# Edge stage of a graph transformer: the first columns of the sums are weighted on ScalarE, the one-hot comparison reads PSUM

### What does this kernel compute?

```python
k, q, v = (typed_linear(x, ntype, W).reshape(n, H, HS) for W in (Wk, Wq, Wv))
k_j, q_i, v_j = (k[src], q[dst], v[src])
kw = rel_apply(k_j, etype, Watt)
a = (kw * q_i).sum(-1) * pri[:, etype].T / SQRT_D
amax = jax.ops.segment_max(a, dst, num_segments=n)
ex = jnp.exp(a - amax[dst])
den = jax.ops.segment_sum(ex, dst, num_segments=n)
alpha = ex / (den[dst] + 1e-16)
m = rel_apply(v_j, etype, Wmsg)
agg = jax.ops.segment_sum(alpha[..., None] * m, dst, num_segments=n)
out = jax.nn.silu(typed_linear(agg.reshape(n, HID), ntype, Wa))
...
```

### What was edited?

Four things change in the edge stage. `gained` is made by ScalarE, with one small activation per tile that reads column 0 of the sums, where VectorE made four tiles' worth in one operation; VectorE then does nothing for `old`. The comparison by edge reads the row of numbers 0 to 127 from PSUM (`row_ps`, in the bank of `alpha_ps` and `scale_ps`, filled once per stage) where it read it from SBUF, and waits for the scale of the batch before. The scans read the table of flags itself, so that ScalarE makes no copy (`seam`) of it. The wait on the flags is moved to the scan that uses `same`.

```diff
@@ buffers
-        seam = sb("seam", [GH, P + 1], BF16)
...
-        alpha_ps, scale_ps = ps_b[:, 0:GH], ps_b[:, P:P + 2 * G]
+        alpha_ps, scale_ps, row_ps = ps_b[:, 0:GH], ps_b[:, P:P + 2 * G], ps_b[:, 2 * P:3 * P]
@@ VectorE
                 def one_hot_by_edge(b):
                     at, n = FIRST[b], SIZES[b]
+                    if b >= 1:
+                        dve.wait_ge(s["scale_sb"], b)
                     if b >= 2:
                         dve.wait_ge(s["sums"], GROUP[b - 1])
                     v.tensor_tensor(hot[b % 2][:, 0:n, :], tab["rank"][:, at:at + n].rearrange("p (g o) -> p g o", o=1).to_broadcast([P, n, P]),
-                                    c["row"][:, :].rearrange("p (o r) -> p o r", o=1).to_broadcast([P, n, P]), ALU.is_equal).then_inc(s["hot"], 1)
+                                    row_ps.rearrange("p (o r) -> p o r", o=1).to_broadcast([P, n, P]), ALU.is_equal).then_inc(s["hot"], 1)
...
                     dve.wait_ge(s["score_t"], b + 1)
-                    dve.wait_ge(s["flags"], 2 * b + 2)
-                    v.tensor_tensor_scan(fwd[0:m, :], seam[0:m, 0:P], score_t[0:m, :], -BIG, ALU.add, ALU.max).then_inc(s["chain"], 1)
+                    v.tensor_tensor_scan(fwd[0:m, :], tab["seam"][0:m, b, 0:P], score_t[0:m, :], -BIG, ALU.add, ALU.max).then_inc(s["chain"], 1)
...
                     dve.wait_ge(s["exp_t"], b + 1)
+                    dve.wait_ge(s["flags"], b + 1)
...
-                def gains(b, k):
-
-                    four, q = FOURS[b][k], GROUP[b] + k
-                    dve.wait_ge(s["scale_sb"], b + 1)
-                    dve.wait_ge(s["sums"], q + 1)
-                    if q >= BANKS:
-                        dve.wait_ge(s["joined"], UNTIL[q - BANKS])
-                    v.tensor_tensor(gained[q % BANKS][:, 0:len(four)], ps_sum[q % BANKS][:, 0:len(four), 0], scale[b % 2][:, 1, four[0]:four[-1] + 1],
-                                    ALU.mult).then_inc(s["gained"], 1)
...
-                    if has(old, 0):
-                        gains(old, 0)
...
+                v.tensor_copy(row_ps, c["row"][:, :]).then_inc(s["zeroed"], 1)
@@ ScalarE
                     q = GROUP[b] + k
+                    act.wait_ge(s["sums"], q + 1)
+                    if k == 0:
+                        act.wait_ge(s["scale_sb"], b + 1)
+                    if q >= BANKS:
+                        act.wait_ge(s["joined"], UNTIL[q - BANKS])
+                    for n, g in enumerate(FOURS[b][k]):
+                        a.activation(gained[q % BANKS][:, n:n + 1], ps_sum[q % BANKS][:, n, 0:1], ACT.Copy,
+                                     scale=scale[b % 2][:, 1, g:g + 1]).then_inc(s["gained"], 1)
                     for n, g in enumerate(FOURS[b][k]):
                         w, tile = windows(act, regs, b, g), FIRST[b] + g
-                        if n == 0:
-                            act.wait_ge(s["gained"], q + 1)
+                        act.wait_ge(s["gained"], tile + 1)
...
                 def flags(b):
-                    m, first = SIZES[b] * H, FIRST[b] % G * H
+                    m = SIZES[b] * H
                     if b >= 1:
                         act.wait_ge(s["alpha"], b)
-                    of_batch = tab["seam"][first:first + m, FIRST[b] // G, :]
-                    a.activation(seam[0:m, :], of_batch, ACT.Copy).then_inc(s["flags"], 1)
-                    a.activation(same[0:m, :], of_batch, ACT.Relu, bias=c["ones"][first:first + m, 0:1]).then_inc(s["flags"], 1)
+                    a.activation(same[0:m, :], tab["seam"][0:m, b, :], ACT.Relu, bias=c["ones"][0:m, 0:1]).then_inc(s["flags"], 1)
```

More of the change, by code:

```diff
@@ L1295, in own_maxima @@
                     dve.wait_ge(s["score_t"], b + 1)
-                    dve.wait_ge(s["flags"], 2 * b + 2)
-                    v.tensor_tensor_scan(fwd[0:m, :], seam[0:m, 0:P], score_t[0:m, :], -BIG, ALU.add, ALU.max).then_inc(s["chain"], 1)
+                    v.tensor_tensor_scan(fwd[0:m, :], tab["seam"][0:m, b, 0:P], score_t[0:m, :], -BIG, ALU.add, ALU.max).then_inc(s["chain"], 1)
                     dve.wait_ge(s["chain"], b * CHAIN + 1)
-                    v.tensor_tensor_scan(top[0:m, ::-1], seam[0:m, 1:P + 1][:, ::-1], fwd[0:m, ::-1], -BIG, ALU.add, ALU.max).then_inc(s["chain"], 1)
+                    v.tensor_tensor_scan(top[0:m, ::-1], tab["seam"][0:m, b, 1:P + 1][:, ::-1], fwd[0:m, ::-1], -BIG, ALU.add, ALU.max).then_inc(s["chain"], 1)
                     dve.wait_ge(s["chain"], b * CHAIN + 2)
@@ L1307, in own_shares @@
                     dve.wait_ge(s["exp_t"], b + 1)
+                    dve.wait_ge(s["flags"], b + 1)
                     v.tensor_tensor_scan(upto[0:m, :], same[0:m, 0:P], exp_t[0:m, :], 0.0, ALU.mult, ALU.add).then_inc(s["chain"], 1)
                     dve.wait_ge(s["chain"], b * CHAIN + 3)
-                    v.tensor_tensor_scan(total[0:m, ::-1], seam[0:m, 1:P + 1][:, ::-1], upto[0:m, ::-1], -BIG, ALU.add, ALU.max).then_inc(s["chain"], 1)
+                    v.tensor_tensor_scan(total[0:m, ::-1], tab["seam"][0:m, b, 1:P + 1][:, ::-1], upto[0:m, ::-1], -BIG, ALU.add, ALU.max).then_inc(s["chain"], 1)
                     dve.wait_ge(s["chain"], b * CHAIN + 4)
@@ L1384, in step @@
                         own_shares(mid)
-                    if has(old, 1):
-                        gains(old, 1)
                     if mid is not None:
@@ L1394, in step @@
                         products(new, 3)
-                    if has(old, 2):
-                        gains(old, 2)
                     if new is not None:
                         scores(new)
-                    if has(old, 3):
-                        gains(old, 3)
                 v.memset(acc[:, :], 0.0).then_inc(s["zeroed"], 1)
@@ L1405, in _ @@
                 v.tensor_copy(number_ps, c["number"][:, :]).then_inc(s["zeroed"], 1)
-                dve.wait_ge(s["zeroed"], 4)
+                v.tensor_copy(row_ps, c["row"][:, :]).then_inc(s["zeroed"], 1)
+                dve.wait_ge(s["zeroed"], 5)
                 one_hot(0)
@@ L1417, in means @@
                     q = GROUP[b] + k
+                    act.wait_ge(s["sums"], q + 1)
[6 more added lines that the diff above has]
+                                     scale=scale[b % 2][:, 1, g:g + 1]).then_inc(s["gained"], 1)
                     for n, g in enumerate(FOURS[b][k]):
                         w, tile = windows(act, regs, b, g), FIRST[b] + g
-                        if n == 0:
-                            act.wait_ge(s["gained"], q + 1)
+                        act.wait_ge(s["gained"], tile + 1)
                         if tile == 0:
-                            act.wait_ge(s["zeroed"], 4)
+                            act.wait_ge(s["zeroed"], 5)
                         else:
```

### Where does the old version spend its time?

The page is one execution under the profiler, slowest core; times in us unless marked ns, Lnnn a source line. Parts: engine busy times, 40 slices in busy tenths (PEclk is TensorE's granted clock), DMA queues, the critical chain, the costliest instruction groups (busy, mean ns, idle before and its releaser), DMA issues. The chain is left out here.

```text
span 2893.5 us, 49121 instructions
## 1 busy us (share of the span) xinstructions
PE 1758.3 (61%) x11035; PEld 1547.2 (53%) x11035; DVE 2348.8 (81%) x5620; ACT 1307.2 (45%) x4704; POOL 2048.8 (71%) x2030
## 2 busy tenths in 40 slices
PE   1967556566666666556577646556665655656566
PEld 1855445555555555555455445555555555555444
DVE  6977678888888888888677778888888888888588
ACT  0037524444444444444577624444444444444555
POOL 2736677777777777777377677777777777777276
PEclk8579867777777777777698867777777777777655
DMA  5548876555555656555277766565656656555311
GB/s 133 84 174 350 308 207 175 174 175 175 173 175 176 178 177 178 173 174 161 71 273 277 275 201 174 175 176 175 174 176 177 177 175 175 173 175 163 127 46 38
DMA packets 386053, 512.90 MB, mean 177 GB/s; under 512 B 74933, under 2 KB 297835, under 8 KB 373268
## 3 DMA queue, kind: packets, MB, share of 16 engines
q0 software_dynamic: 101952, 328.62, 35.8%
q1 hardware_dynamic: 274712, 179.39, 21.2%
q10 hardware_dynamic: 9104, 1.86, 0.3%
HBM read 382.63 MB, written 142.96 MB: 182 GB/s over the span
## 5 line engine op out<-in xcount | busy, mean ns | idle before, releaser
L1249 POOL DMA_INDIRECT g_rows<-node_kv,edge_key_sb x1564 | 1585.4, 1014 | 482.7 <-issue 470.4
L1426 ACT ACTIVATE acc<-g_ps_sum 128x127 f32 x1564 | 414.2, 265 | 682.5 <-DVE g_gained L1359 550.8
L1489 PE MATMUL g_ps_q<-g_qw,g_hot_t 128*128 128x128 f32 x3128 | 616.0, 357 | 55.2 <-DMA g_qw<-node_q 55.2
L1489 PEld LDWEIGHTS g_ps_q<-g_qw,g_hot_t 128*128 128x128 f32 x3128 | 573.9, 271 | 61.4 <-DMA g_qw<-node_q 56.4
L1430 ACT ACTIVATE acc<-acc,g_gained,g_scale x1564 | 600.0, 384 | 1.0 <-issue 0.2
L1478 PE MATMUL g_ps_sum<-g_hot,g_rows 128*128 128x128 f32 x3128 | 587.1, 356 | 1.6 <-ACT acc L1430 1.6
L1478 PEld LDWEIGHTS g_ps_sum<-g_hot,g_rows 128*128 128x128 f32 x3128 | 566.4, 274 | 2.1 <-ACT acc L1430 2.0
L1281 DVE TENSOR_TENSOR g_rows<-g_rows,g_ps_q 128x512 f32<-128x512 f32 (+1 forms) x446 | 264.0, 610 | 237.0 <-DMA g_rows<-node_kv,edge_key_sb 208.2
L1512 PE MATMUL g_ps_a<-g_ends,head_of_row 112*8 112x56 f32 x224 | 36.9, 263 | 613.4 <-DVE g_alpha L1316 613.4
L1512 PEld LDWEIGHTS g_ps_a<-g_ends,head_of_row 112*8 112x8 f32 x224 | 13.6, 88 | 631.7 <-issue 631.7
L1445 ACT ACTIVATE g_exp_t<-g_shifted 112x128 f32<-112x128 f32 x112 | 34.6, 309 | 504.1 <-DVE g_shifted L1301 504.1
(11 more groups left out here) (249 smaller groups left out, 2919.3 us busy)
## 6 DMA issues: line engine op xcount, KB each, us to landing
g_qw<-node_q SPq DMA_DIRECT2D x1564, 64.0 KB
g_rank_row<-edge_rank SPq DMA_DIRECT2D x110, 448.0 KB
g_rows<-node_kv,edge_key_sb POOLq DMA_INDIRECT x1564
node_agg<-n_agg SPq DMA_DIRECT2D x24, 256.0 KB, 2.1
node_rows<-node_x SPq DMA_DIRECT2D x2, 1792.0 KB
node_q<-l_blank_q SPq DMA_DIRECT2D x1, 3200.0 KB
node_q<-n_q_sb,node_slot POOLq DMA_INDIRECT x112
node_kv<-n_kv,node_id POOLq DMA_INDIRECT x112, 5.0
```

The source lines that it names most:

```text
L1249: g_.indirect_dma_start(out=rows[b % U][:, g, :], out_offset=None, in_=scratch["kv"][:, :], in_offset=bass.IndirectOffsetOnAxis(ap=tab["ke ...
L1426: a.activation(acc[:, bass.ds(w + 1, P - 1)], ps_sum[q % BANKS][:, n, 1:P], ACT.Copy).then_inc(s["copied"], 1)
L1489: ins = t.matmul(ps_q[q % BANKS][:, n, :], hot_t[b % 2][:, g, :], qw[b % 2][:, g, :], start=True, stop=True)
```

### How long did it take before?

| what | value |
|---|---|
| profiled execution | 2895.22 us, its span 2893.5 us |
| VectorE busy | 2348.8 us, 81% |
| GpSimd busy | 2048.8 us, 71% |
| TensorE matmul busy | 1758.3 us, 61% |
| ScalarE busy | 1307.2 us, 45% |
| DMA, mean | 177 GB/s |
| VectorE, from 400 to 1400 us: `gained`, 128x4 form (L1359) | 164 times, 151 ns of one |
| VectorE, from 400 to 1400 us: comparison by edge (L1270) | 54 times, 2018 ns of one |

### What was predicted before the run?

The prediction took GpSimd's gathers to bound the edge stages: 2899 us, less 106 us for the stretched gathers, plus 4 us that small VectorE operations may keep, gave 2797 us, range 2775 to 2832.

### Did it help?

The kernel now needs 3.4% less time.

The changed kernel took 2799.77 us (median) against 2898.9 us before: a ratio of 0.9656, 95% interval 0.9646 to 0.9667, or 99 us less. The forecast was 2797 us. One of ten executions of the kernel before and two of nine of the changed one were slow, some 50 us longer than the rest; the ratio is of the fast ones alone.

The account below looks back on a forecast made before the run.

Parts of the forecast that it names:

- GpSimd sets the pace, though VectorE is busier: Edge stages: GpSimd's 1564 gathers, 1.014 us each with 0.30 us of issue between, set the pace; VectorE waits 208.2 us.
- the gather under that comparison begins its work only when it ends: Comparison by edge, both inputs in SBUF: the gather starting during it takes 1.77 us, not 0.95, ending 0.82 us after it.
- The sum: Whole kernel: 2899 - 106 + 4 = 2797 us, the 106 us from removing the stretched gathers in the edge stages.
- 4 us kept back for small operations: Edge stages: VectorE's small operations with both inputs in SBUF remain and may keep a few microseconds; 4 us in the sum.
- ScalarE's added work does no harm: Edge stages: 14 one-column activations a batch, about 0.2 us each, cause no delay of the second exponential that VectorE couldn't absorb.
- The way to a slower kernel: PSUM row read at half rate (4.0 us), second exponential 1.5 us late: VectorE 19.4 us a batch, about 2990 us; slower: 0.02.
- The rest of the change: Edge stages: the copy and the `gained` work alone would bring nothing, being off the path.

### Why was the prediction right?

**The cause.** One gather of the 14 in a batch started while VectorE ran a comparison with both inputs in SBUF, was held until it ended, and GpSimd, which sets the pace of the edge stages, was late by that much. With the row of numbers in PSUM, the gathers take the undisturbed 0.95 us in the mean, and their time falls from 1585.4 to 1481.5 us. The whole change took 2799.77 us against 2898.9 us. In a second set of runs, beside a kernel before of 2903.19 us, that one edit alone took 2797.42 us, and all of the change but that edit 2909.18 us.

**The span follows the gathers one for one.** The pages of six kernels, in us ("gathers, busy" is the time of all 1564):

| kernel | gathers, busy | mean of one | span | span less gathers |
|---|---|---|---|---|
| before | 1585.4 | 1.014 | 2893.5 | 1308.1 |
| the change | 1481.5 | 0.947 | 2794.6 | 1313.1 |
| before, with the PSUM row alone | 1483.8 | 0.949 | 2795.3 | 1311.5 |
| the change, row in SBUF | 1599.8 | 1.023 | 2909.4 | 1309.6 |
| the change, number of the other comparison in SBUF | 1597.0 | 1.021 | 2908.4 | 1311.4 |
| before, both comparisons with both inputs in SBUF | 1744.6 | 1.115 | 3052.5 | 1307.9 |

Over 258 us of span the last column moves by 5.2 us. This includes kernels with and without VectorE's work for the old batch, and with ScalarE 218 us busier or not.

**The step "GpSimd sets the pace, though VectorE is busier"** held. It was read from the releasers: before, GpSimd's idle time between gathers was its own issue (470.4 of 482.7 us), while VectorE, 81% busy, waited 208.2 us for gathered rows. After, these waits are 127.5 us, so GpSimd still leads, by less.

**The step "the gather under that comparison begins its work only when it ends"** held. From 400 to 1200 us of the kernel before there are 44 such comparisons and 44 gathers over 1.2 us, and the end of the stretched gather lies 0.82 us after the comparison's in the median (0.81 to 0.82 us, with the gather's start anywhere from 0.56 to 1.20 us into it). In the same stretch of the kernel after, no gather of 640 is over 1.2 us. That the place of the inputs decides, and not this operation, was shown by giving the other comparison both inputs in SBUF: its gather went to 1.85 us and the kernel to 2914.07 us.

The Trainium skill, "SBUF — State Buffer", section "Who interferes with whom", says the same of the cause: a VectorE instruction with two SBUF inputs contends with a GpSimd instruction that reads SBUF, because its second input comes through the read interface that the two share.
```profile
384.92 2.08 DVE L1270 TENSOR_TENSOR g_hot<-edge_rank_sb,row_iota 128x1792 f32<-128x1792 bf16 x1
384.95 0.94 POOL L1249 DMA_INDIRECT g_rows<-node_kv,edge_key_sb  x1 [0.30 <-issue]
```

A comparison that reads PSUM stays at 2.01 to 2.02 us wherever a gather starts. So a gather seems to hold VectorE in a short part near its start only; this reading is of few events, and no experiment was made for it.

**The sum** was 106 us off the gathers, with 4 us kept back for small operations. The gathers gave 103.9 us and the span 98.9 us. Of the 4 us kept back the gathers used 2.0 (1481.5 less 1564 times 0.946). The other 5.0 us lie outside the gathers of the edge stages: from the first gather to the last, the two stages together went from 2063.2 to 1959.2 us, 104.0 us less, while GpSimd's idle time before the gathers of the sums by node, behind each stage, rose from 123.1 to 128.5 us. The forecast had no term for this, and the gathers, with 103.9 us for the 102 forecast (106 less 4), made up part of it.

**The step "ScalarE's added work does no harm"** held. I expected about 0.2 us for one of the 1564 small activations. The page gives a mean length of 0.259 us, but neighbours overlap: four in a row take 0.70 to 0.72 us, and all together keep ScalarE busy for 282.2 us, 0.18 us for one. It had waited 550.8 us for the same values. The softmax's second exponential, which was the danger, runs at 811.75 us beside VectorE's product that ends at 813.60, and VectorE's next operation starts at 813.53 without a wait.

**The way to a slower kernel** (the comparison reads a PSUM row at half rate) did not come: 2.01 us from PSUM, 2.02 from SBUF. Its price was added up wrongly too: 19.4 us a batch against the 17.5 us of GpSimd after the change is 1.9 us more in each of 112 batches, about 213 us, so about 3010 us and not 2990.

**The rest of the change** (the `gained` work and the flags' copy) was forecast to bring nothing. With only the PSUM row left out of it, the kernel had a ratio of 1.0017 (1.0008 to 1.0027) to the one before. The held gathers are 0.13 us longer in the mean of its trace than in that of the kernel before, as the comparison lies otherwise against them; that this is all of the 0.17% is not shown.

### What carries over to other kernels?

Look for the engine whose idle time is its own issue time, not for the busiest one, and then for single long members in a row of equal instructions: 0.95, 0.95, 1.77. What another engine was doing at that moment, and how long after it the long one ends, points to a cause, which moving an input of that operation then tests. Where GpSimd issues gathers at a steady rate and sets the pace, give a long VectorE operation with two inputs at least one in PSUM: here a small constant copied there once per stage was worth 99 us of 2899, and work taken off VectorE, busy 81% of the span, was worth nothing.

### What did the runs show of the hardware?

- The hold is not a fixed cost. Gathers start every 1.25 us and the comparison takes 2.02 us, so that one nearly always starts under it. The held gather ends about 0.82 us after the comparison, wherever in the comparison it began, so that its length is set by the phase of the two: started 1.07, 0.98, 0.82 and 0.58 us into a comparison of 2.02 us it took 1.77, 1.86, 2.02 and 2.26 us. Over all traces the held gathers took 1.57 to 2.81 us.
- Two long comparisons with both inputs in SBUF cost the kernel 147 us more than one, and the second cost more than the first.
- The scan of 0.43 us whose inputs are both in SBUF is still there, and holds gathers too. In the kernel after, 24 of the 26 gathers over 0.97 us start in the first 0.2 us of it and end about 0.75 us after it (the other two are the first of each stage):

```profile
422.33 0.42 DVE L1309 TENSOR_TENSOR_SCAN g_ps_a<-g_same,g_exp_t 112x128 f32<-112x128 bf16 x1
...
422.38 1.13 POOL L1248 DMA_INDIRECT g_rows<-node_kv,edge_key_sb  x1 [0.30 <-issue]
```

  The scan is too short to cost much: the 640 gathers from 400 to 1200 us take 606.3 us, 0.9 us over 0.946 us each. Which part of a gather needs what the comparison holds was not tried.
